# First weight chunks in smaller pieces, nine warm-up matmuls, the ids issued last

## The edit

The load of chunk 0 is cut into three transfers (A11, A21, then A12 and A22) instead of two, that of chunk 1 into two instead of one, and the splits of chunk 1 follow in three pieces. Chunk 1 on the first half is multiplied in the same loop as chunk 0, with a wait per piece. The ids are issued after all of these loads instead of third. The warm-up has 9 matmuls instead of 14. GpSimd begins with the second half of x when x tile 2 has landed instead of tile 3, and issues the constants behind it instead of ahead.

```diff
--- before.py
+++ after.py
@@ -39,7 +39,7 @@
 C_ID = C_OWN + HS * NB
 C_SEL = C_ID + RC
 CONSTS = C_SEL + P
-WARMUP = 14
+WARMUP = 9
 SCRATCH = 2048
 
 
@@ -175,7 +175,7 @@
 
         ids_in, cst_in, lang_in, rt_in, q_in, bd_in, ad_in = sems("ids_in", "cst_in", "lang_in", "rt_in", "q_in", "bd_in", "ad_in")
         x_in = [sem(f"x_in{k}") for k in range(HALVES * KD)]
-        w0_in, w1_in, w_in = [sem("w0_in0"), sem("w0_in1")], sem("w1_in"), sem("w_in")
+        w0_in, w1_in, w_in = sems("w0_in0", "w0_in1", "w0_in2"), sems("w1_in0", "w1_in1"), sem("w_in")
         a_in, b_in, wd_in, l1_in = ([sem(f"{n}{i}") for i in range(2)] for n in ("a_in", "b_in", "wd_in", "l1_in"))
         warm_zero, rt_zero, idle_zero = sems("warm_zero", "rt_zero", "idle_zero")
         x_hi, x_lo, a_hi, a_lo, b_hi, b_lo = sems("x_hi", "x_lo", "a_hi", "a_lo", "b_hi", "b_lo")
@@ -229,19 +229,25 @@
         @block.sync
         def _(sp):
             def load_w0(j):
-                sp.dma_start(w_raw[:, 2 * j:2 * j + 2, :], w_gu[0, :, 2 * j * QT:2 * j * QT + 2 * QT]).then_inc(w0_in[j], 16)
+                a, b = ((1, 2), (0, 1), (2, 4))[j]
+                sp.dma_start(w_raw[:, a:b, :], w_gu[0, :, a * QT:b * QT]).then_inc(w0_in[j], 16)
+
+            def load_w1(j):
+                sp.dma_start(w_sum[:, 2 * j:2 * j + 2, :], w_gu[1, :, 2 * j * QT:2 * j * QT + 2 * QT]).then_inc(w1_in[j], 16)
 
             def load_x(k):
                 sp.dma_start(XF[:, k, half(0)], x[0, :, k, :]).then_inc(x_in[k], 16)
 
             load_w0(0)
             load_x(0)
-            sp.dma_start(ids_sb[:, :], ids[0:1, :]).then_inc(ids_in, 16)
+            load_w0(1)
             load_x(1)
-            load_w0(1)
+            load_w0(2)
             load_x(2)
             load_x(3)
-            sp.dma_start(w_sum[:, :, :], w_gu[1]).then_inc(w1_in, 16)
+            load_w1(0)
+            load_w1(1)
+            sp.dma_start(ids_sb[:, :], ids[0:1, :]).then_inc(ids_in, 16)
             sp.wait_ge(ids_in, 16)
             who = {}
 
@@ -320,10 +326,10 @@
             nc.gpsimd.memset(f32(idle[:, :]), 0.0).then_inc(idle_zero, 1)
             nc.gpsimd.memset(warm[:, :], 0.0).then_inc(warm_zero, 1)
             nc.gpsimd.memset(f32(RT[:, :]), 0.0).then_inc(rt_zero, 1)
-            pool.wait_ge(x_in[3], 16)
-            pool.dma_start(cst[:, :], consts[:, :]).then_inc(cst_in, 16)
+            pool.wait_ge(x_in[2], 16)
             for k in range(KD):
                 pool.dma_start(XF[:, k, half(1)], x[1, :, k, :]).then_inc(x_in[KD + k], 16)
+            pool.dma_start(cst[:, :], consts[:, :]).then_inc(cst_in, 16)
             pool.dma_start(lang_i[:, :], ids[1:2, :].partition_broadcast(P)).then_inc(lang_in, 16)
 
             def copy_b(c):
@@ -354,13 +360,23 @@
                     high(a_tile(b, 0), a_of(b)).then_inc(a_hi, 1)
 
             def split_w(c):
-                act.wait_ge(w1_in if c == 1 else w_in, 16 if c == 1 else 16 * (c - 1))
+                act.wait_ge(w_in, 16 * (c - 1))
                 if c >= 2:
                     act.wait_ge(w_free, c - 1)
                 raw = raw_of(c)
                 if c < PLAIN:
                     high(WSH[c % 2][:, A21, :], raw[:, 0, :]).then_inc(s_hi, 1)
                 high(WSH[c % 2][:, A11:A22 + 1, :], raw[:, 1:4, :]).then_inc(w_hi, 1)
+
+            def split_first(c, part):
+                raw = raw_of(c)
+                if part == 2:
+                    act.wait_ge((w0_in[2], w1_in[1])[c], 16)
+                    high(WSH[c][:, A12:A22 + 1, :], raw[:, 2:4, :]).then_inc(w_hi, 1)
+                else:
+                    act.wait_ge(w1_in[0] if c else w0_in[part], 16)
+                    slot, name = ((A11, w0_hi), (A21, s_hi))[part]
+                    high(WSH[c][:, slot, :], raw[:, 1 - part, :]).then_inc(name, 1)
 
             def split_s(c):
                 act.wait_ge(s_sum, c - PLAIN + 1)
@@ -464,16 +480,15 @@
                 last.then_inc(rt_hi, 1)
 
 
-            act.wait_ge(w0_in[0], 16)
-            high(WSH[0][:, A11, :], w_raw[:, 1, :]).then_inc(w0_hi, 1)
+            split_first(0, 0)
             split_x(0)
-            high(WSH[0][:, A21, :], w_raw[:, 0, :]).then_inc(s_hi, 1)
+            split_first(0, 1)
             split_x(1)
-            act.wait_ge(w0_in[1], 16)
-            high(WSH[0][:, A12:A22 + 1, :], w_raw[:, 2:4, :]).then_inc(w_hi, 1)
+            split_first(0, 2)
             split_x(2)
             split_x(3)
-            split_w(1)
+            for part in range(3):
+                split_first(1, part)
             split_x(4)
             split_x(5)
             split_a(0)
@@ -644,6 +659,16 @@
                 dve.wait_ge(w_hi, c + 1)
                 rest(WSL[c % 2][:, A11:A22 + 1, :], raw[:, 1:4, :], WSH[c % 2][:, A11:A22 + 1, :]).then_inc(w_lo, 1)
 
+            def split_first(c, part):
+                raw = raw_of(c)
+                if part == 2:
+                    dve.wait_ge(w_hi, c + 1)
+                    rest(WSL[c][:, A12:A22 + 1, :], raw[:, 2:4, :], WSH[c][:, A12:A22 + 1, :]).then_inc(w_lo, 1)
+                else:
+                    slot, high_name, low_name = ((A11, w0_hi, w0_lo), (A21, s_hi, s_lo))[part]
+                    dve.wait_ge(high_name, c + 1)
+                    rest(WSL[c][:, slot, :], raw[:, 1 - part, :], WSH[c][:, slot, :]).then_inc(low_name, 1)
+
             def sum_w(c):
                 i = c - PLAIN
                 dve.wait_ge(w_in, 16 * (c - 1))
@@ -736,17 +761,15 @@
                 rest(WDL[wd_slot(n)][:, :], wd_raw[n % 2][:, :], WDH[wd_slot(n)][:, :]).then_inc(wd_lo, 1)
 
 
-            dve.wait_ge(w0_hi, 1)
-            rest(WSL[0][:, A11, :], w_raw[:, 1, :], WSH[0][:, A11, :]).then_inc(w0_lo, 1)
+            split_first(0, 0)
             split_x(0)
-            dve.wait_ge(s_hi, 1)
-            rest(WSL[0][:, A21, :], w_raw[:, 0, :], WSH[0][:, A21, :]).then_inc(s_lo, 1)
+            split_first(0, 1)
             split_x(1)
-            dve.wait_ge(w_hi, 1)
-            rest(WSL[0][:, A12:A22 + 1, :], w_raw[:, 2:4, :], WSH[0][:, A12:A22 + 1, :]).then_inc(w_lo, 1)
+            split_first(0, 2)
             split_x(2)
             split_x(3)
-            split_w(1)
+            for part in range(3):
+                split_first(1, part)
             split_x(4)
             split_x(5)
             split_a(0)
@@ -1063,21 +1086,20 @@
             pe.wait_ge(idle_zero, 1)
             for i in range(WARMUP):
                 nc.tensor.matmul(PB[3][:, :], idle[:, 0:P], idle[:, :], start=True, stop=True)
-            for k in range(KD):
-                for bank, s in ((PB[4], (A11, A12)[k // 2]), (PB[5], (A21, A22)[k // 2])):
-                    wh, wl = slot(0, s, k % 2)
-                    if k in (0, 2):
-                        pe.wait_ge(w_hi if k else s_hi if s == A21 else w0_hi, 1)
-                    pe.wait_ge(x_hi, k + 1)
-                    nc.tensor.matmul(bank[:, :], wh, PH[:, k, half(0)], start=(k == 0), stop=False, skip_group_check=True)
-                    pe.wait_ge(x_lo, k + 1)
-                    nc.tensor.matmul(bank[:, :], wh, PL[:, k, half(0)], start=False, stop=False, skip_group_check=True)
-                    if k in (0, 2):
-                        pe.wait_ge(w_lo if k else s_lo if s == A21 else w0_lo, 1)
-                    nc.tensor.matmul(bank[:, :], wl, PH[:, k, half(0)], start=False, stop=False, skip_group_check=True)
-            pe.wait_ge(s_lo, 2)
-            pe.wait_ge(w_lo, 2)
-            plain_main(1, 0)
+            for c in range(2):
+                gate, up = (PB[n] for n in PLAIN_BANKS[c, 0])
+                for k in range(KD):
+                    for bank, s in ((gate, (A11, A12)[k // 2]), (up, (A21, A22)[k // 2])):
+                        wh, wl = slot(c, s, k % 2)
+                        if k in (0, 2):
+                            pe.wait_ge(w_hi if k else s_hi if s == A21 else w0_hi, c + 1)
+                        pe.wait_ge(x_hi, k + 1)
+                        nc.tensor.matmul(bank[:, :], wh, PH[:, k, half(0)], start=(k == 0), stop=False, skip_group_check=True)
+                        pe.wait_ge(x_lo, k + 1)
+                        nc.tensor.matmul(bank[:, :], wh, PL[:, k, half(0)], start=False, stop=False, skip_group_check=True)
+                        if k in (0, 2):
+                            pe.wait_ge(w_lo if k else s_lo if s == A21 else w0_lo, c + 1)
+                        nc.tensor.matmul(bank[:, :], wl, PH[:, k, half(0)], start=False, stop=False, skip_group_check=True)
             t_gu(0)
             t_gu(1)
             plain_main(0, 1)
```

## The program it belongs to

```python
x = x + ffn0(cond0(x))          # x: (8, 128, 512) float32
x = x + (cond1(x) -> ffn1)      # ffn1 applied to cond1's result
# cond0: gate = x@Wg.T + lora(A[ids], B[ids]); up the same;  F = 1376, rank 16, 16 adapters
#        down = (silu(gate) * up) @ Wd.T + lora of that, the adapter chosen per sample by ids
# ffn0:  int8 weights times block scales, 512x512, plus bias
# cond1: 512x512 product + top-2 of 8 LoRA experts, router biased by a second list of ids
# ffn1:  512x512 product + bias + top-2 of 8 LoRA experts
```

## Where the time went without the edit

| what | before |
|---|---|
| time, median of 3 runs | 309.84 us (309.70 to 309.96) |
| profiled execution, time | 309.69 us |
| its span | 307.9 us |
| TensorE matmul busy | 303.0 us, 98% of the span |
| VectorE busy / ScalarE busy | 191.0 us (62%) / 140.5 us (46%) |
| share of the chain that ended last on TensorE | 92% |
| granted TensorE clock, mean | 0.999 |
| first read of an id by SyncE (L250) | 4.3 us |
| a_raw transfers, issue to landing, min / median / max | 2.1 / 4.0 / 4.7 us |

### Its profile

The page is one execution under the profiler, slowest core; times in us unless marked ns, Lnnn a source line. Parts: engine busy times, 40 slices in busy tenths (PEclk is TensorE's granted clock), DMA queues, the critical chain, the costliest instruction groups (busy, mean ns, idle before and its releaser), DMA issues.

```text
span 307.9 us, 4139 instructions
## 1 busy us (share of the span) xinstructions
PE 303.0 (98%) x1378; PEld 246.4 (80%) x1378; DVE 191.0 (62%) x383; ACT 140.5 (46%) x248; POOL 9.4 (3%) x22
## 2 busy tenths in 40 slices
PE   8999999999999999999999999999999999999995
PEld 6898887888888888888888877888877878778784
DVE  1599899736757466765646668845656564453444
ACT  4489867416464555556453555622243430400100
POOL 2400000000000000000000000000000000000000
PEclk9999999999999999999999999999999999999999
DMA  6825532513040413212035632123000000000303
GB/s 194 261 69 175 179 107 65 149 47 120 18 125 15 132 42 99 82 40 52 0 104 201 244 96 76 34 54 152 0 0 3 0 0 0 2 0 0 138 0 136
DMA packets 13574, 24.72 MB, mean 80 GB/s; under 512 B 2994, under 2 KB 6450, under 8 KB 13170
## 3 DMA queue, kind: packets, MB, share of 16 engines
q1 hardware_dynamic: 12722, 22.13, 21.9%
q0 software_dynamic: 832, 2.34, 3.0%
HBM read 21.18 MB, written 2.10 MB: 76 GB/s over the span
## 4 chain that ended last, share of the span: by engine, by line
PE 92%; DVE 3%; ACT 2%; issue 1%; POOL 0%; ACTq 0%; POOLq 0%
PE bank L959 26%; PE bank L960 26%; PE bank L961 25%; PE bank L979 3%; PE bank L1065 2%; PE bank L1032 2%; PE bank L1031 2%; PE bank L1200 1%; PE bank L1201 1%; DVE XF L952 1%; DVE act L702 1%; PE bank L974 1%; PE bank L973 1%; PE bank L1074 1%; PE bank L1077 1%
## 5 line engine op out<-in xcount | busy, mean ns | idle before, releaser
L959 PE MATMUL bank<-PH,WSH 128*128 128x512 f32 x88 | 34.6, 394 | 0.2 <-ACT bank L341 0.2
L960 PE MATMUL bank<-PL,WSH 128*128 128x512 f32 x88 | 34.5, 392 | 0.0
L961 PE MATMUL bank<-PH,WSL 128*128 128x512 f32 x88 | 34.3, 390 | 0.0
L959 PE MATMUL bank<-PH,LH 128*128 128x512 f32 x80 | 31.6, 395 | 0.0
L961 PE MATMUL bank<-PH,LL 128*128 128x512 f32 x80 | 31.2, 389 | 0.0
L960 PE MATMUL bank<-PL,LH 128*128 128x512 f32 x80 | 31.1, 389 | 0.0
L959 PE MATMUL bank<-TXH,WSH 128*128 128x512 f32 x64 | 25.0, 391 | 0.0
L960 PE MATMUL bank<-TXL,WSH 128*128 128x512 f32 x64 | 25.0, 390 | 0.0
L961 PE MATMUL bank<-TXH,WSL 128*128 128x512 f32 x64 | 24.9, 389 | 0.0
L959 PEld LDWEIGHTS bank<-PH,WSH 128*128 128x128 f32 x88 | 16.6, 188 | 3.7 <-ACT bank L341 0.6
L961 PEld LDWEIGHTS bank<-PH,WSL 128*128 128x128 f32 x88 | 16.5, 188 | 3.6
(11 more groups left out here) (173 smaller groups left out, 663.8 us busy)
## 6 DMA issues: line engine op xcount, KB each, us to landing
wd_raw<-in_w_dn SPq DMA_DIRECT2D x22, 256.0 KB, 2.7
w_raw<-in_w_gu SPq DMA_DIRECT2D x9, 512.0 KB, 3.4
l_raw<-in_l_w SPq DMA_DIRECT2D x2, 1536.0 KB, 7.0
out_t<-XF SPq DMA_DIRECT2D x8, 256.0 KB, 2.1
b_raw<-in_b_gu SPq DMA_DIRECT2D x88, 16.0 KB, 1.7
BGU<-BGU POOLq DMA_DIRECT2D x9, 128.0 KB, 2.2
XF<-in_x SPq DMA_DIRECT2D x4, 256.0 KB, 5.1
XF<-in_x POOLq DMA_DIRECT2D x4, 256.0 KB, 5.4
```

The source lines that it names most:

```text
L959: nc.tensor.matmul(bank, wh, mh, start=start, stop=False, skip_group_check=True)
L960: nc.tensor.matmul(bank, wh, ml, start=False, stop=False, skip_group_check=True)
L961: return nc.tensor.matmul(bank, wl, mh, start=False, stop=stop, skip_group_check=True)
```

## Forecast, written ahead of the run

TensorE bounds the start, but late ids delay SyncE's serial chain and ScalarE; the 0.7 us front gain only lengthens the wait. TensorE loses 2.3 to 4.9 us: 309.84 + 3.5 = 313.3 us, range 310.8 to 315.3.

## Timing with the edit

Change in run time: +1.3%.

The changed kernel takes 313.89 us, the median of 6 runs (313.69 to 315.13), beside 309.93 us for the kernel before in the same rounds (309.70 to 310.59): a ratio of 1.0131, 95% interval 1.0113 to 1.0150. It is slower by about 4.0 us. The profiled execution took 313.93 us, with a span of 312.1.

The account below looks back on a forecast made before the run.

Parts of the forecast that it names:

- The ids' landing and the serial chain: SyncE's first loads: ids issued near 4.9 are read at 7.0 to 9.6 instead of 4.3, moving A and B issues 2.7 to 5.3 us.
- What lies between: From the last B tile to ScalarE's first SiLU: nothing absorbs the shift except about 0.4 us of waiting for TensorE.
- The sum: Whole kernel: TensorE loses 2.3 to 4.9 us and is full afterwards, 309.84 + 3.5 = 313.3 us.
- The front gain: TensorE's start: five fewer warm-ups let products begin near 6 instead of 7.43, worth about 0.7 us, only lengthening a later wait.
- The prediction's way to the other side: SyncE's loads: small ids descriptor overtakes big transfers, b_raw issues run quicker, 0.7 us is kept, 309.1 us; chance of faster 0.09.

## Review

### Why the prediction was right

The main cause, shown from both sides: the change issues the 32 bytes of adapter ids behind 2 MB of weights and x, where they land at 9.5 us instead of before 4.3, and all loads of adapter tiles wait for them. SyncE's 8 A loads and 16 B loads are issued 5.2 us later, ScalarE waits 3.69 us for the first B tiles, and TensorE's next product behind ScalarE's work starts 4.06 us later. With the old kernel and only this moved, the time rose from 309.60 to 314.13 us, a ratio of 1.0136 (1.0114 to 1.0159); with the changed kernel and only this undone, it was 309.93 beside 309.60, a ratio of 1.0008 (0.9997 to 1.0019). The change as a whole measured 313.89 beside 309.93.

- **The ids' landing and the serial chain.** The prediction had SyncE read its first id at 7.0 to 9.6 us, from an issue near 4.9 and the 2.1 to 4.7 us that the eight A loads of the old kernel took to land. It was read at 9.50. The A and B issues moved by 5.15 and 5.18 us, near the top of the 2.7 to 5.3 that was given. The step was right, but its middle was too low by a misreading: those eight loads were issued between 5.3 and 13.0 us, not all at the ids' place in the burst. The one issued at 5.3 took 4.4 us; those issued at 6.4, 7.5, 8.6 and 9.7 took 3.7, 2.8, 2.3 and 2.1 us, as the burst ran out. The first of them alone would have given about 4.4 us, beside the 4.50 measured.
- **What lies between.** The prediction held that the last B tile lands just as ScalarE splits it, so that nothing absorbs the shift but the 0.4 us for which the first SiLU waits for TensorE. That looks at the wrong tile. In the changed kernel ScalarE waits 3.69 us for the first B group, the eight tiles of chunk 0, and from there it works in one piece. In the kernel before, the last tile of that group was issued at 17.52, landed at 19.4 and lay until ScalarE split the group at 20.76: 1.3 us of slack that the prediction did not see. In the changed kernel it landed at 25.12, 5.7 us later, and the split moved by 4.38 us, to 25.14. The SiLU's wait took up another 0.3 us, about as predicted, and the plain product of chunk 2 moved by 4.06 us.
- **The sum.** 3.5 us were predicted, 2.3 to 4.9 as the bounds; 4.0 were measured. That the middle came so near is partly luck, for two errors worked against each other: with the measured shift of 5.2 us the prediction's sum gives 4.8, and the slack that it missed, less the 0.5 us by which the last tile of the first B group took longer to land, takes 0.8 of that back. That the loss is B's, and not that of the A tiles, is shown by the old kernel with B alone issued 4.55 us later: TensorE did not wait at the LoRA A products, and 3.3 us were lost at a ratio of 1.0107 (1.0079 to 1.0135).
- **The front gain.** About 0.7 us was predicted, held to that by the landing of x tile 1, and said to be worthless. In the changed kernel the LoRA A products began 0.88 us earlier (17.31 instead of 18.19). TensorE did not wait for x tile 1, which was ready some 0.5 us earlier too; it waited 0.9 us for x tile 0. The gain then went into the wait for the A tiles. With the ids third and all else of the change kept, those products began at 18.50, since x tile 2 came later: the gain is not a steady one.
- **What the prediction missed.** TensorE waits 1.9 us for the A tiles, and runs at the lower clock behind it. The windows of the changed kernel around it show that (us; busy us and count for each engine, then the granted clock, DMA share, GB/s):

```profile
19.00:21.20 2.20, 0.34 (x3) 0.09 (x2) 0.90 (x4) 1.25 (x5) 0.00 (x0) 1.00 0.20 55
21.20:24.60 3.40, 3.38 (x16) 3.38 (x17) 2.50 (x3) 0.26 (x1) 0.00 (x0) 0.51 0.13 30
24.60:30.00 5.40, 5.40 (x26) 4.47 (x24) 3.10 (x4) 4.73 (x6) 0.00 (x0) 0.99 0.32 81
```

  Sixteen matmuls took 3.4 us at a granted clock of 0.51, that is at 1.2 GHz, where the same sixteen took about 1.9 us before. It cost nothing: TensorE would otherwise have waited that much longer for ScalarE, as the 0.2 and 0.8 us that it still waits there show. In the old kernel with only the ids moved last, whose mean granted clock was 1.000, the plain product of chunk 2 starts 13.89 us behind the split of the first B group, here 13.91. Other executions of the same kernel, with a mean granted clock of 1.000, took 313.86 and 313.95 us, the profiled one with 0.993 took 313.93.

The prediction's way to the other side, the small transfer overtaking the large ones, did not happen in SyncE's queue. Nor did it in GpSimd's: with the ids issued from there at 5.62 us, and all else as in the changed kernel, they took 4.69 us and the kernel 314.86 us. What holds them up there is not settled: the DMA engines were mostly 80% busy or more until 9 us, but only 20 to 50% from 9.2 to 10.2, and the ids landed at 10.31. Nothing was run that tells the engines' queues from a slower way of issuing by GpSimd, whose issue took 0.64 us where SyncE's took 0.34. The Trainium skill, DMA: Bandwidth & Descriptors, section "Issuing engines are not separate DMA queues", says that transfers issued by different engines run on the same 16 DMA engines and interleave there. The run with GpSimd agrees that another issuer is no way around a burst, with its 4.69 us beside 4.50. The same page of the Trainium skill, section "Queues, rings and completion order", says that a DMA engine takes turns between queues packet by packet; by that rule alone one would expect a small transfer in a queue of its own to come through early, which this run doesn't show.

### What to carry to other kernels

Before a small load is moved behind large ones, ask who reads it: where its value addresses further loads, its landing starts a serial chain of issues (here 24 of them, 17 us), and its delay is paid in full, less the slack that it meets on the way (here 1.3 us at the first B tiles and 0.3 us at the first SiLU). Read the cost from the landing times of transfers issued at that point of the burst, not from a range over all of them, and follow the chain to the first consumer that waits for data. A lead that TensorE gains in front is worth nothing when the next thing it needs comes from a chain that started elsewhere.

### What was not expected of the hardware

- A 32-byte load took as long to land as the burst around it. Issued at 3.56 us behind 1.5 MB of loads, it took 4.48 us and landed at 8.05. Issued behind 2 MB, it landed at 9.5 both when issued at 4.04 (5.48 us) and when issued at 4.99 (4.50 us). Of those 2 MB about 0.56 had moved by 5 us in the changed kernel. Moving the load to GpSimd's queue did not help, 4.69 us.
- A wait of 1.9 us on TensorE was followed by 3.4 us at 0.51 of the clock, and with the ids issued by GpSimd a wait of 2.1 us by 3.4 us at 0.50. The wait of 0.9 us behind the nine warm-ups was not: the products behind it ran at 0.23 us each almost at once, at a granted clock of 1.00. Nor were waits of 1.4 and 1.6 us in the old kernel with the ids last and with B alone late. It does not come every time: four of the six executions of the changed kernel had a mean granted clock of 1.000.
